# Tile 1's token rows by a one-hot product, token rows in two halves, attention probabilities turned by row halves with projections in one block

## The edit

Attention: each 125 x 125 transpose becomes two pieces, over rows 0 to 63 and rows 64 to 124, which go to two PSUM banks and are issued alternately; the pieces of the last key chunk go to bank 7, or bank 5 for the last two units. The turned probabilities of u are made right after the scores of u+2. The six projections of the next head pair run in one block in the third unit of a pair. VectorE finds the maxima of u+2 before it scales u+1, and ScalarE copies the turned probabilities of u, not of u-1.

Experts: tile 1's rows are a second one-hot product into bank 4, which ScalarE copies to `xs`; `xs` holds the two column halves of 64 token rows on 128 partitions, each tile's load is two DMAs, and its transposes are pairs on two row halves, after one small extra matmul. The load of the second half of expert 1's first weights no longer waits for tile 1's rows; those of its second weights wait for the scatter and for the one-hot product.

Beside these, the two gate weights share one padded buffer, and the window loops take their end register without the mask that their start keeps.

```diff
@@ -46,6 +47,19 @@
 ASCALE = HD ** -0.5
 HALF = [(0, 312), (312, 313)]
 PART = [(0, 2 * NP), (2 * NP, 3 * NP)]
+QROWS = [(0, 64), (64, NP)]
+LAST = PAIRS * NC - 2
+BLOCK = 2
+
+
+def blocks_before(u):
+
+    return min(PAIRS, 1 + (u + NC - 1 - BLOCK) // NC)
+
+
+def tails_bank(u):
+
+    return 7 if u < LAST else 5
...
-        PT = at(o_p, NP, 2 * NC, 2 * NP)
-        assert o_p + 4 * NC * NP <= AR - 3 * KC * P
+        PT = at(o_p, NP, 2 * NC, 2 * P)
+        assert o_p + 4 * NC * P <= AR - 3 * KC * P
...
-        xs = at(o_E, TT, D)
+        xs = at(o_E, P, D // 2)
...
@@ -432,9 +448,9 @@
             second_bias(0, 0)
             full(sp, "gate0", -1)
             first_weights(1, 1, 0)
-            sp.wait_ge(M["xs"], 16)
             first_weights(1, 1, 1)
-            sp.wait_ge(M["xsT"], 1)
+            sp.wait_ge(scattered, 16 * NC)
+            sp.wait_ge(second_rows, 1)
             second_weights(1, 1, 0)
             second_weights(1, 1, 1)
             second_bias(1, 1)
@@ -559,18 +578,19 @@
                     in_=N3[:, c, :], in_offset=None).then_inc(scattered, 16)
             pool.wait_ge(scattered, 16 * NC)
 
-            pool.dma_start(xs, xs_dram[TT:2 * TT, :]).then_inc(M["xs"], 16)
             pool.wait_ge(slots_ready, 1)
             stored_tiles = pool.value_load(tiles[0:1, 2, 1:2], min_val=EX - 1, max_val=MAXT - 1)
             with pool.Fori(0, stored_tiles) as g:
-                pool.wait_ge(M["xsT"], g + 2)
-                pool.dma_start(xs, xs_dram[bass.ds((g + 2) * TT, TT), :]).then_inc(M["xs"], 16)
+                pool.wait_ge(M["xsT"], g * 2 + 4)
+                for q in range(2):
+                    pool.dma_start(xs[q * TT:(q + 1) * TT, :], xs_dram[bass.ds((g + 2) * TT, TT), q * (D // 2):(q + 1) * (D // 2)]
+                                   ).then_inc(M["xs"], 16)
                 pool.wait_ge(M["yv"], g + 2)
                 for q in range(2):
                     pool.dma_start(ys_dram[bass.ds(g * TT, TT), q * (D // 2):(q + 1) * (D // 2)],
                                    ys[q * TT:(q + 1) * TT, :]).then_inc(M["st"], 16)
             pool.wait_ge(M["st"], stored_tiles * 32 + 16)
-            pool.wait_ge(M["xs"], stored_tiles * 16 + 16)
+            pool.wait_ge(M["xs"], stored_tiles * 32 + 32)
             pool.wait_ge(M["h"], stored_tiles * 2)
             pool.nop().then_inc(M["done"], 1)
             for c in range(NC):
@@ -832,20 +852,38 @@
 
                 def turned(u):
 
-                    for h in range(2):
-                        pe.wait_ge(s["prob"], 2 * u + h + 1)
-                        if u:
-                            pe.wait_ge(s["pTc"], 3 * (u - 1) + h + 1)
-                        for j in range(4):
-                            mm = pe.transpose(bank(3 + h, NP, NP, NP * j), Sx[u % 3][h][:, j * NP:(j + 1) * NP],
-                                              ident[0:NP, 0:NP])
-                        mm.then_inc(s["pT"], 1)
+                    def piece(g, h, j):
+                        r0, r1 = QROWS[g]
+                        o = 512 * (3 + g) + 64 * (4 * h + j) if j < 4 else 512 * tails_bank(u) + 64 * (2 * h + g)
+                        return pe.transpose(psum[0:NP, o:o + r1 - r0], Sx[u % 3][h][r0:r1, j * NP:(j + 1) * NP],
+                                            ident[r0:r1, r0:r1])
+
+                    pe.wait_ge(s["prob"], 2 * u + 1)
+                    if u:
+                        pe.wait_ge(s["pTc"], 3 * (u - 1) + 2)
+                    for j in range(4):
+                        piece(0, 0, j)
+                        piece(1, 0, j)
+                    pe.wait_ge(s["prob"], 2 * u + 2)
                     if u:
                         pe.wait_ge(s["pTc"], 3 * u)
+                    if u < LAST:
+                        pe.wait_ge(s["vc"], 2 * blocks_before(u))
+                    else:
                         pe.wait_ge(s["ctx"], u)
-                    for h in range(2):
-                        mm = pe.transpose(bank(5, NP, NP, NP * h), Sx[u % 3][h][:, 4 * NP:N], ident[0:NP, 0:NP])
-                    mm.then_inc(s["pT"], 1)
+                    piece(0, 0, 4)
+                    piece(1, 1, 0)
+                    piece(0, 1, 4).then_inc(s["low"], 1)
+                    piece(1, 1, 1)
+                    piece(0, 1, 0)
+                    piece(1, 1, 2)
+                    piece(0, 1, 1)
+                    piece(1, 1, 3).then_inc(s["pT"], 1)
+                    piece(0, 1, 2)
+                    pe.wait_ge(s["low"], u + 1)
+                    piece(1, 0, 4)
+                    piece(0, 1, 3).then_inc(s["pT"], 1)
+                    piece(1, 1, 4).then_inc(s["pT"], 1)
 
                 def context(u):
 
@@ -853,11 +891,13 @@
                     pe.wait_ge(s["pTc"], 3 * u + 3)
                     if c == 0:
                         pe.wait_ge(s["vc"], 2 * i + 2)
+                    if u:
+                        pe.wait_ge(s["ctx"], u)
                     for j in range(NC):
                         for h in range(2):
                             mm = pe.matmul(psum[h * HD:(h + 1) * HD, 5 * 512 + 256:5 * 512 + 256 + NP],
                                            vv[i % 2][:, j, h * HD:(h + 1) * HD],
-                                           PT[:, u % 2 * NC + j, h * NP:(h + 1) * NP],
+                                           PT[:, u % 2 * NC + j, h * P:h * P + NP],
                                            start=(j == 0), stop=(j == NC - 1))
                     mm.then_inc(s["av"], 1)
 
@@ -876,15 +916,20 @@
                     i, c = divmod(u, NC)
                     if u + 2 < PAIRS * NC:
                         scores(u + 2)
-                    if i + 1 < PAIRS:
-                        for n in ((0, 1), (2,), (3,), (4,), (5,))[c]:
+                    if u < LAST:
+                        turned(u)
+                    if c == BLOCK and i + 1 < PAIRS:
+                        for n in range(6):
+                            if n == 1:
+                                pe.wait_ge(s["pTc"], 3 * (u + 1))
                             projection(i + 1, n)
-                    if u >= PAIRS * NC - 2:
+                    if u >= LAST:
                         pe.wait_ge(s["vc"], 2 * PAIRS)
-                        early(u - (PAIRS * NC - 2), s["ctx"])
+                        early(u - LAST, s["ctx"])
                     if u:
                         context(u - 1)
-                    turned(u)
+                    if u >= LAST:
+                        turned(u)
                 pe.wait_ge(s["max"], 2 * PAIRS * NC)
                 early(2, s["ctx"])
                 context(PAIRS * NC - 1)
@@ -944,14 +989,21 @@
             pe.wait_ge(first_hot, 1)
             for k4 in range(KC):
                 for c in range(NC):
-                    mm = pe.matmul(bank(5, P, TT, TT * k4), N3[:, c, k4 * P:(k4 + 1) * P], slot_hot[:, c, :],
+                    mm = pe.matmul(bank(COL_BANKS[k4 // 2], P, TT, TT * (k4 % 2)), N3[:, c, k4 * P:(k4 + 1) * P], slot_hot[:, c, :],
                                    start=(c == 0), stop=(c == NC - 1))
-            mm.then_inc(M["xsT"], 1)
+            mm.then_inc(M["xsT"], 2)
+            pe.wait_ge(second_hot, 1)
+            for c in range(NC):
+                for q in range(2):
+                    mm = pe.matmul(psum[q * TT:(q + 1) * TT, 4 * 512:4 * 512 + D // 2], next_hot[:, c, :],
+                                   N3[:, c, q * (D // 2):(q + 1) * (D // 2)], start=(c == 0), stop=(c == NC - 1))
+            mm.then_inc(second_rows, 1)
             pe.wait_ge(slot_wide, 1)
             for c in range(NC):
                 mm = pe.matmul(psum[:, 6 * 512 + (c // 4) * 512 + (c % 4) * NP:6 * 512 + (c // 4) * 512 + (c % 4 + 1) * NP],
                                slot_rows[:, c, :], ident[0:NP, 0:NP], start=True, stop=True)
             mm.then_inc(slot_turned, 1)
+            pe.wait_ge(second_out, 1)
             pe.wait_ge(slots_ready, 1)
             pe.nop().then_inc(M["y"], 1)
 
@@ -974,7 +1026,6 @@
                                     mm.then_inc(M["h"], 1)
                                 elif b == 1:
                                     mm.then_inc(M["h_half"], 1)
-                        pe.wait_ge(M["xs"], (g + 1) * 16)
                         for b in range(2):
                             pe.wait_ge(M["hs"], g * 2 + b + 1)
                             pe.matmul(bank(HT_BANKS[b][0], P, 1), hs[0:TT, b * D:b * D + P], ident[0:TT, 0:1],
@@ -987,10 +1038,15 @@
                                     if j4 == 3:
                                         mm.then_inc(M["hT"], 1)
                             if b == 0:
-                                for k4 in range(KC):
-                                    mm = pe.transpose(bank(5, P, TT, TT * k4), xs[:, k4 * P:(k4 + 1) * P],
-                                                      ident[0:TT, 0:TT])
-                                mm.then_inc(M["xsT"], 1)
```

(90 more changed lines are left out.)

## The program it belongs to

```python
def attention_0(x):                      # b=1, s=625, H=8, HD=64
    scores = einsum("bqhd,bkhd->bhqk", q, k) / sqrt(HD)
    o = einsum("bhqk,bkhd->bqhd", softmax(scores), v) @ Wo + bo
def moe_0(t):
    probs = softmax(t @ gate_W + gate_b); idx = argmax(probs); gw = max(probs)
    hid = gelu(einsum("nd,edf->enf", t, W1) + b1)
    out = one_hot(idx) . (einsum("enf,efd->end", hid, W2) + b2) * gw
for l in range(2):                       # graph attention over 20000 edges
    scores = einsum("ehd,ehd->eh", q[tgt], k[srcidx])
    w = segment_softmax(scores, tgt)     # the kernel does it densely, with edge counts as a mask
    agg = segment_sum(w * v[srcidx], tgt)
```

## Baseline

| | us |
|---|---|
| median of three runs | 1137.88 (1135.78 to 1138.45) |
| profiled execution: time / span | 1139.18 / 1137.6 |
| TensorE matmul busy | 1087.7 (96%) |
| VectorE / ScalarE busy | 561.7 / 373.8 |
| attention, three times: context products, L858, x1200 | 77.4 busy |
| attention: transposes, L840, x480 (L847 makes the other 120) | 67.9 busy |
| experts: first product L971, x448 / second product L1003, x896 | 99.2 / 103.6 busy |
| experts: all waits of TensorE for token rows / for weights | 3.2 / 4.9 |

### One profiled run, no edit

The page is one execution under the profiler, slowest core; times in us unless marked ns, Lnnn a source line. Parts: engine busy times, 40 slices in busy tenths (PEclk is TensorE's granted clock), DMA queues, the critical chain, the costliest instruction groups (busy, mean ns, idle before and its releaser), DMA issues.

```text
span 1137.6 us, 20475 instructions
## 1 busy us (share of the span) xinstructions
PE 1087.7 (96%) x7489; PEld 733.2 (64%) x7490; DVE 561.7 (49%) x1409; ACT 373.8 (33%) x971; POOL 108.0 (9%) x145
## 2 busy tenths in 40 slices
PE   3899999999999989999999899999999999999999
PEld 2588746468777654455555577887577778755764
DVE  7898867745445422112211445453334555587641
ACT  1112222035455411122212345554124555412630
POOL 1000670020000021001101430000000000001000
PEclk9999999999999989999999999999999999999999
DMA  4100485000000369800799841000210000010001
GB/s 133 38 1 2 117 216 213 1 28 29 20 10 1 149 234 407 346 18 18 310 403 408 292 179 29 29 29 1 74 56 29 29 29 1 1 37 0 1 2 44
DMA packets 21405, 112.73 MB, mean 99 GB/s; under 512 B 5127, under 2 KB 6904, under 8 KB 15198
## 3 DMA queue, kind: packets, MB, share of 16 engines
q1 hardware_dynamic: 15864, 100.95, 23.6%
q0 software_dynamic: 5472, 10.83, 3.8%
HBM read 102.78 MB, written 8.98 MB: 98 GB/s over the span
## 4 chain that ended last, share of the span: by engine, by line
PE 85%; DMA 5%; DVE 4%; issue 3%; ACT 2%; POOL 1%; DVEq 0%; SPq 0%; POOLq 0%
PE psum L623 12%; PE psum L804 10%; PE psum L1003 7%; PE psum L971 6%; PE psum L827 6%; PE psum L858 6%; PE psum L809 5%; PE psum L840 5%; PE psum L691 4%; PE psum L1130 3%; PE psum L1034 3%; PE psum L641 3%; PE psum L1108 3%; DMA arena<-in_moeW 3%; PE psum L761 2%
## 5 line engine op out<-in xcount | busy, mean ns | idle before, releaser
L623 PE MATMUL psum<-arena 128*125 128x512 f32 x320 | 141.6, 599 | 0.8 <-ACT arena L1204 0.7
L1234 ACT ACTIVATE arena<-arena,small 125x625 f32<-125x625 f32 x120 | 97.0, 809 | 90.5 <-DVE small L1625 90.5
L804 PE MATMUL psum<-arena 128*128 128x313 f32 (+1 forms) x384 | 110.0, 435 | 2.3 <-ACT arena L1172 1.4
L1003 PE MATMUL psum<-arena 128*64 128x256 f32 x896 | 103.6, 390 | 5.1 <-DMA arena<-in_moeW 4.6
L623 PEld LDWEIGHTS psum<-arena 128*125 128x125 f32 x320 | 59.8, 190 | 74.7 <-issue 72.0
L1309 ACT ACTIVATE arena<-psum,cols 128x64 f32<-128x64 f32 x224 | 47.5, 363 | 183.8 <-PE psum L985 183.8
L971 PE MATMUL psum<-arena 128*64 128x512 f32 x448 | 99.2, 594 | 3.2 <-DMA arena<-in_moeW 2.2
L804 PEld LDWEIGHTS psum<-arena 128*128 128x128 f32 x384 | 70.0, 189 | 31.2 <-ACT arena L1172 2.5
L1003 PEld LDWEIGHTS psum<-arena 128*64 128x64 f32 x896 | 64.8, 140 | 38.7 <-issue 8.2
L1625 DVE CUSTOM_DVE_ANT_0 arena<-psum,cnt_adj 125x625 f32<-125x625 f32 x80 | 61.5, 806 | 54.9 <-PE psum L827 54.9
L1242 ACT ACTIVATE arena<-psum 125x500 f32<-125x500 f32 x120 | 63.8, 584 | 72.6 <-PE psum L840 72.6
(11 more groups left out here) (300 smaller groups left out, 1437.5 us busy)
## 6 DMA issues: line engine op xcount, KB each, us to landing
arena<-in_moeW SPq DMA_DIRECT2D x32, 2048.0 KB, 19.8
arena<-in_att SPq DMA_DIRECT2D x36, 256.0 KB, 2.7
arena<-in_l1W SPq DMA_DIRECT2D x2, 2048.0 KB, 12.1
token_rows<-arena POOLq DMA_DIRECT2D x19, 128.0 KB, 5.3
rows<-in_rows SPq DMA_DIRECT2D x1, 2240.0 KB
expert_rows<-arena POOLq DMA_DIRECT2D x17, 128.0 KB, 5.1
arena<-in_gnnWo SPq DMA_DIRECT2D x2, 1024.0 KB, 6.2
arena<-token_rows POOLq DMA_DIRECT2D x14, 128.0 KB, 6.6
```

Of the source, the lines that this page charges most:

```text
L623: mm = pe.matmul(bank(b, NP, D), srcT[:, k, c * NP:(c + 1) * NP], w[:, k, :], start=(k == 0), stop=(k == KC - 1))
L804: mm = pe.matmul(bank(b, P, width), aw[:, w, k, :], srcT[:, k, o:o + width], start=(k == 0), stop=(k == KC - 1))
L1003: mm = pe.matmul(psum[q * TT:(q + 1) * TT, 4 * 512:4 * 512 + D // 2], hT[:, f, :], EW2[par][:, f, q * (D // 2):(q + 1) * (D // 2)], start= ...
L1234: act.activation(Sx[u % 3][h], Sx[u % 3][h], ACT.Exp, bias=small[0:NP, 80 + n:81 + n], scale=-1.0, accum_out=small[0:NP, 120 + n:121 + n]) ...
```

## Expected

The prediction took TensorE to bound attention, busy through all of a pair's 32.60 us. Attention 8 us plus experts 6 us (5 - 1.5 + 4 - 1.4) gave 14 us: 1124 us, range 1114 to 1133.

## Timing with the edit

Run time went down by 1.5%.

The changed kernel takes 1119.08 us (median of four, 1117.04 to 1120.07) where the kernel before, run beside it, takes 1137.68 us. The ratio is 0.9849, 95% interval 0.9829 to 0.9869: 15 to 19.5 us less. The profiled execution took 1117.04 us with a span of 1115.5 us. The profiled executions lie at the outer ends (1139.18 us before, 1117.04 us after), so the two traces differ by 22.1 us, more than the medians do (18.6 us).

A forecast was written before the change was run, and what follows sets the result against it.

The forecast's parts named there:

- Pieces at 0.05 us each: Attention: twenty row-half pieces take about 1.0 us against 1.29 for ten transposes, gaining 0.25 to 0.3 us a unit.
- Units limited by VectorE and ScalarE at 3.7 us: Attention units without projections: VectorE's and ScalarE's 3.3 to 3.4 us of work plus waits make them run at 3.7 us.
- TensorE's sum of 3.55 us: Attention units without projections: scores 1.26, context 1.29 and pieces 1.0 make about 3.55 us of TensorE.
- The feared way to a slower kernel: Attention: block starves VectorE and ScalarE 14 us, later units over 4.2 us, pieces gain nothing: 1143 us; slower 0.05.
- the forecast of 8 us for attention: All attention: pieces and projections in one block, with units at 3.7 us, give 8 us.
- Experts: 6 us forecast: Expert stage: 5 - 1.5 + 4 - 1.4 = 6 us gained.
- The wait of 3.24 us for tile 1's rows: Expert stage: this wait goes and the second product behind it takes about 7.1 instead of 8.80 us: 5 us gained.
- what is put in front of the first product: Expert stage: the new product costs some 1.5 us that aren't hidden.
- where the waits for weights had been: Expert stage: weight stream starts earlier, 2 MB move into the scatter, later waits shrink: about 4 us gained.
- The 0.1 us a tile for the extra small matmul: Expert stage: the extra small matmul costs 0.1 us a tile, 1.4 us in all.

## Looking back

### Why the forecast had the right direction and missed sizes

**The main cause.** The change took 18.6 us off by the medians (15 to 19.5), and attention is the largest part of it. The attention gives 10.3 of the 22.1 us between the two traces: three stages of 148.68, 149.26 and 147.45 us became 144.95, 145.97 and 144.16. It is the row-half pieces (twenty transposes over 64 or 61 rows in place of ten whole ones in each of the 60 units of attention) and the new order together. In the new order the transposes stand right behind the scores, the six projections of the next head pair are one block, and VectorE finds the next maxima ahead of the division. With whole transposes in the new order and block the three stages are 4.5 us shorter than in the old kernel; with the pieces in the old order they are 0.8 us longer; with both they are 10.3 us shorter. The experts' stage gives 7.2 us in the traces (putting its old form back cost 5.5 to 6.6 us), and unmasked loop ends in the window stage give 3.6 us, measured alone. By the ratios the whole is 17.2 us, and without 5.5 and 3.6 some 8 us are left for attention, so what the traces give it and what the times give it differ by about 2 us.

**Pieces at 0.05 us each: nearly right, but it depends on what stands before them.** The forecast took 1.0 us for twenty pieces from the transposes of the expert stage and expected 0.25 to 0.3 us a unit. Right behind the scores, which also use 64 rows at a time, they took 1.09 us, 0.20 us less than ten whole ones. Behind the context product, which uses 125 rows, they took 1.36 us. So the gain forecast for the pieces was too large: 0.20 us a unit came instead of 0.25 to 0.3. 18 of the 20 units of each attention have the cheap place, and the last two have the dear one. The Trainium skill, page TensorE: Matmul & The Clock Gate, section Step-by-step: what each phase is for, says that a weight load is pulled ahead of running products where the row groups don't conflict or where it goes to the background weight buffer; the 1.09 against 1.36 us don't contradict that, but the cause of the difference wasn't measured by itself. The Trainium skill, page TensorEngine Tiling (Array Packing), section Gotcha 1: PSUM Pressure, says that different row tiles write to different PSUM banks; sixteen of the twenty pieces do so here (banks 3 and 4), the four of the last key chunk share one bank with a wait between the row halves, and no run tried otherwise.

**Units limited by VectorE and ScalarE at 3.7 us: wrong.** The forecast feared that with the projections in one block the other units would be held by the other two engines. A unit took 3.57 us, the plain sum of scores 1.26, pieces 1.09 and context product 1.22, without a wait. That TensorE's sum of 3.55 us in the forecast came so near is partly luck: it took 1.29 us for the context product, which is its busy time with overlap, where the chain has 1.22, and 1.0 for the pieces, where they took 1.09. The feared way to a slower kernel, a starved VectorE and ScalarE with units of over 4.2 us behind each block, didn't come either: the block took 13.01 us, and the units behind it 3.57. The old order had such a limit in its last pair, where maxima waited behind the division of the unit before: 4.0 us from maxima to maxima, also with the pieces in it. In the new order the last pair too runs at 3.57 us. No run put VectorE's order back alone.

**What the forecast of 8 us for attention left out.** The block itself: six projections take 13.01 us together and 13.83 spread over five units, 0.82 us for each of nine blocks, 7.4 us by these rows; no run moved the block alone. Against this stand costs at both ends. Until its first output product, an attention gains 18 x 0.20 + 3 x 0.82 = 6.1 us, and 5.1 us came in attention 0: its first unit waits 0.55 us for VectorE's maxima, and its first pieces, by the timeline, take 1.36 us where later ones take 1.25. In attentions 1 and 2 there is a further wait of 1.07 us before the output product. Behind that point each stage loses again, 1.4, 0.8 and 0.8 us, with the pieces between full-height products (1.36 us against 1.29 for whole transposes); about half of the 1.4 us are two waits for VectorE's copies of the context, 0.20 and 0.85 us where the kernel before had one wait of 0.36. The old order with pieces has these same losses.

**Experts: 6 us forecast, 7.2 in the traces, with the terms off in both directions.** The experts work through tiles of 64 token slots, numbered from 0, each with a first and a second product. The wait of 3.24 us for tile 1's rows and the slow second product of tile 0 behind it (8.80 us) went, as forecast: 5.9 us from the end of the first product to the end of the second. But what is put in front of the first product cost 5.3 us, not 1.5, and this is the term that was furthest off: 2.3 us of one-hot product, 1.2 us more of wait, and 1.7 us because the first product ran at 8.77 instead of 7.09 us. The slow product moved from behind one wait to behind another. The granted clock was 0.50 in the 4 us behind the wait in the old kernel and 0.57 in the 4 us behind the new one's, 0.50 in the first 3 of them. So removing the wait by itself gave 0.5 us in that trace, and nearly all the gain came where the waits for weights had been: from the end of tile 0 to the second product of tile 3 it is 39.6 instead of 45.6 us, 5.9 us, where 4 were forecast (the last 0.8 of the 7.2 us came behind that). That the weight stream's earlier start carries much of this is shown by holding back the one load of 2 MB: waits of 1.02 and 2.08 us came back, and the kernel took 3.5 us more. Its first product kept its pace; against another trace with the new expert part that kept it too, the way from the last output product of attention 0 to the second product of tile 3 was 87.2 instead of 82.8 us. This front part of the gain is in every trace: 82.8 to 85.1 us in the four with the whole new expert part, 89.0 to 91.3 in the three with the old one. The 0.1 us a tile for the extra small matmul, 1.4 us in the sum, didn't come: a tile takes 15.40 us in both; that the pairs on two row halves make up for it is likely and wasn't measured by itself.

**The window loops: not in the sum at all.** The forecast passed over the mask of the loop ends. By the program's text, leaving it out removes one register instruction per turn of the loop on two engines that feed each other there, and alone it gave 3.6 us (2.3 to 5.1): 90 products in 5.51 instead of 5.76 us, and 1.3 instead of 3.6 us of waits of TensorE for VectorE (0.9 in the changed kernel). Without it the change is worth about 15 us where 14 were forecast; that closeness is partly luck, as it rests on errors that cancel.

**Still open.** The experts' stage ends with the last expert's weights, with the DMA engines full for its last 80 us or so. From the second product of tile 3 to attention 1 the changed kernel's trace took 175.5 us at about 408 GB/s. The four other traces with the new expert part or nearly all of it, all from one chip, took 177.5 to 183.8 us at 400 to 404 GB/s; the three with the old part, at 407 to 408 GB/s, took 176.3 to 176.5 us. Where one load was held back, where the window ends were masked and where the pieces stood in the old order, the last half product waited 2.75 to 4.15 us for its weights, not 1.25, and then took 5.4 to 6.5 us, not 3.7. So several microseconds of the gain can be lost at the end of that stream, and the times of these runs hold such a loss beside what each of them changed. No trace of the old part is known to be from that chip, so whether the new loads or the chip cause it stays unsettled. It stays open too what lengthens the wait before the first product (0.75, 1.40 and 1.65 us with the old expert part, 1.94 to 2.62 with the new one). The new wait for ScalarE's copy of tile 1's rows stands there, but in the changed kernel's trace that copy ended at 399.67 us and TensorE ran out of work only at 400.55, so it isn't what TensorE waited for there.

### What to carry to other kernels

Where TensorE is the bound, the order of shapes on it is a cost of its own: work on row halves belongs next to other work on row halves, and products of one shape together in a block. A restructuring for one engine should also let the chained engines (maxima before division here) run ahead: with the old order the last pair of attention 0 kept its 4.0 us a unit, whatever its transposes cost. And in a short loop that two engines walk in step, one register instruction per turn is worth a look.

### What the hardware showed that was not expected

- The same twenty pieces (64 or 61 rows, 125 columns loaded, 64 or 61 streamed) took 1.09 us behind 64-row products and 1.36 us behind 125-row ones; the scores took 1.12 us behind pieces and 1.26 behind a full-height product.
- Six projections took 0.82 us less in one block than spread over five units.
- A wait of 1.9 to 2.6 us before the first product was followed by a slow product (8.5 to 8.8 us instead of 7.09) in three traces and not in two others (2.0 and 2.6 us), so such a wait didn't always lower the clock: it was 0.50 in the first 3 us of one such slow product, and 1.00 throughout the two that kept their pace.
- One register instruction in each turn of a loop of six small product groups, as the program's text has it, cost 3.6 us of the kernel's time over 37 turns.
- The last half product of the experts, behind a wait of 2.75 to 4.15 us for its weights, took 5.4 to 6.5 us, and 3.67 us behind waits of 1.25 to 1.94 us.
